# A graph network on one core: one-hots by src stored in 8 bits and loaded again, dense fronts further ahead, transposes of the next block first

**Trace summary.** How to read it: one execution, slowest core, us unless ns; L and a number is a source line. 1 busy time by engine, 2 the same in 40 slices (tenths; PEclk the granted TensorE clock), 3 DMA queues, 4 the chain that set the end, 5 groups by cost and what they waited for, 6 DMA issues and landing times.

```text
span 10234.1 us, 185993 instructions
## 1 busy us (share of the span) xinstructions
PE 6644.4 (65%) x46642; PEld 5928.3 (58%) x46642; DVE 6362.2 (62%) x14404; ACT 3417.6 (33%) x8867; POOL 5079.3 (50%) x4833
## 2 busy tenths in 40 slices
PE   7899999800079997655556655566535566666665
PEld 6799999800079997554445554455524555445555
DVE  8899994300066665555666656666567666676656
ACT  0011110000067786333681116811149411681111
POOL 0047778877734445774017750077600577217750
PEclk5555555555589998887898877988869888898886
DMA  9987775566689998776597774977819877997770
GB/s 384 391 247 184 187 184 121 127 157 160 151 264 320 321 324 258 192 192 122 223 363 217 220 165 187 379 217 217 190 44 395 272 215 215 287 363 215 217 168 13
DMA packets 1567394, 2320.66 MB, mean 227 GB/s; under 512 B 974517, under 2 KB 1046057, under 8 KB 1567321
## 3 DMA queue, kind: packets, MB, share of 16 engines
q1 hardware_dynamic: 1227608, 1356.73, 39.2%
q0 software_dynamic: 292608, 911.36, 32.6%
q10 hardware_dynamic: 47104, 51.75, 2.3%
HBM read 1328.55 MB, written 986.78 MB: 226 GB/s over the span
## 4 chain that ended last, share of the span: by engine, by line
POOL 22%; issue 20%; DMA 18%; PE 16%; DVE 15%; ACT 6%; DVEq 1%; ACTq 1%; POOLq 0%; SPq 0%
POOL by_src L578 10%; DMA ring<-gathered,gidx 8%; POOL ring L649 8%; PE ps L759 6%; DMA gathered<-ring 4%; POOL ring L633 4%; PE ps L837 3%; DMA rows<-by_src,gidx 3%; ACT ring L1075 3%; DMA frows<-by_src 2%; ACT hring L1085 2%; PE ps L752 2%; DVE mask L1315 2%; DVE ohj L1225 2%; DVE prod L1303 2%
## 5 line engine op out<-in xcount | busy, mean ns | idle before, releaser
L649 POOL DMA_INDIRECT ring<-gathered,gidx x2176 | 2304.2, 1059 | 2847.0 <-DMA gathered<-ring 2112.2
L578 POOL DMA_INDIRECT by_src<-prow,ppos x1562 | 1710.1, 1095 | 1105.1 <-DMA ppos<-pos 632.5
L987 ACT COPY gidx<-move 128x4 int32 (+1 forms) x816 | 158.5, 197 | 3723.0 <-DMA ring<-gathered,gidx 2385.6
L1392 DVE TENSOR_REDUCE red<-ps 128x256 f32<-128x768 f32 x680 | 650.1, 956 | 1125.4 <-PE ps L837 914.1
L1471 DVE CAST ring<-ps 128x384 bf16<-128x384 f32 x2176 | 1107.3, 552 | 349.5 <-PE ps L752 308.6
L752 PE MATMUL ps<-hring,oht_g 128*128 128x192 bf16 x8704 | 907.7, 246 | 581.8 <-ACT ring L1075 182.9
L752 PEld LDWEIGHTS ps<-hring,oht_g 128*128 128x128 fp8e4 x8704 | 658.5, 97 | 831.0 <-issue 796.3
L1075 ACT CAST ring<-ps 128x384 bf16<-128x384 f32 x2176 | 1127.9, 520 | 11.5 <-PE ps L752 11.4
L759 PE MATMUL ps<-frows,hring 128*128 128x193 f32 x4352 | 1005.9, 384 | 160.9 <-DMA frows<-by_src 128.3
L759 PEld LDWEIGHTS ps<-frows,hring 128*128 128x128 f32 x4352 | 878.4, 231 | 181.4 <-DMA frows<-by_src 133.0
L717 PE MATMUL ps<-snap,oht_e 98*128 98x98 f32 x3130 | 956.2, 445 | 0.0
(11 more groups left out here) (228 smaller groups left out, 12270.2 us busy)
## 6 DMA issues: line engine op xcount, KB each, us to landing
gathered<-ring SPq DMA_DIRECT2D x544, 768.0 KB, 6.2
by_src<-zeros SPq DMA_DIRECT2D x34, 6272.0 KB, 46.3
frows<-by_src SPq DMA_DIRECT2D x544, 392.0 KB
oht_g<-oht SPq DMA_DIRECT2D x544, 256.0 KB, 6.1
gathered<-got SPq DMA_DIRECT2D x136, 776.0 KB
prow<-in_edge_attr_n SPq DMA_DIRECT2D x284, 352.0 KB
bc<-tidrow ACTq DMA_DIRECT2D x313, 160.0 KB
prow<-in_edge_attr SPq DMA_DIRECT2D x142, 352.0 KB
```

What stands on the lines that cost most here:

```text
L578: pool.indirect_dma_start(out=table, out_offset=bass.IndirectOffsetOnAxis(ap=ppos[:, s, j:j + 1], axis=0), in_=prow[:, s, j, :], in_offset ...
L649: pool.indirect_dma_start(out=ring[:, c, :], out_offset=None, in_=gb, in_offset=offsets(g, c % 4)).then_inc(q.got[c], 16)
L1392: return dve.tensor_reduce(red[:, u, :, 0:D], sums_of(bank)[:, :, 0:HW].rearrange("p b (a d) -> p b d a", d=D), AX.X, ALU.add)
```

**Starting point.**

- median of 3 runs: 10247.38 us (10235.4 to 10252.48)
- profiled execution: 10235.93 us, span 10234.1 us
- busy share of the span: PE 65%, PE weight loads 58%, DVE 62%, ACT 33%, POOL 50%
- DMA: 2320.66 MB, mean 227 GB/s

**Computes.**

```python
def _demo_layer(h, src, dst, deg_pos, inv_deg, Wg, Wl, Ws, b):       # three times
    g = h @ Wg
    neigh_mean = segment_sum(h[dst], src, num_segments=n) * inv_deg[:, None]
    extra = neigh_mean @ Wl + h @ Ws
    return elu(g + deg_pos[:, None] * extra + b)
x = _layernorm(x + three_layers(x))
# last layer: h[dst] and three edge features, summed by node over both directions of each edge
target_vec = concatenate([node_feature[node_j], ef, et], axis=1)
neighbors_sum = relu(segment_sum(target_vec @ W1.T + b1, node_i))
out = concatenate([neighbors_sum, source_node_vec], axis=1) @ W2.T + b2
x = _layernorm(x + out)
```

**Patch.**

- Pass by src: ScalarE also copies the four one-hots of each group, as they are, to 8 bits, and they are stored to a new DRAM tensor; VectorE makes the next ones in that buffer only after the copy. The slots for outgoing data are two for each kind, where there were four of one kind.
- Sum passes of the three layers (`k == 1`): VectorE no longer makes the one-hots by src; the SP queue loads them, 256 KB for four blocks, when the sum that used the slot before is done. TensorE uses them as 8-bit weights. In all four sum passes the features' sums go round four PSUM banks, where they went round two.
- Dense parts of the layers: front and transposes of group i + 2 come ahead of the back of group i (before: of group i + 1).
- Last dense part: the first step of the finish of group i (`middle_of`) comes ahead of the front of group i + 1.
- Pass by dst: TensorE transposes block b + 1 ahead of the feature sum and pick of block b; one semaphore after the pick stands for both.

```diff
         # SP, pass by src and sums
+                        sp.wait_ge(q.ones, j + 1)
+                        sp.nop(nofuse=True)
+                        sp.dma_start(blocks(ones_d, 4 * j, 4, SL // 2), together(oht_g[:, 8 + at:12 + at, :])).then_inc(
+                            q.ones_out[g % 2], 16)
...
+                        if q.k == 1 and not last:
+                            sp.wait_ge(q.mm, f + 1)
+                            sp.nop(nofuse=True)
+                            ones(4 * i + (g + 4), g)
                         if not (last and g > 1):
                             sp.wait_ge(feat_mm, f + 1)
                             sp.nop(nofuse=True)
                             fetch(f + 2, g % 2)
         # PE, pass by dst
-                        turned(q, b, u, 2 + u, oh[:, c % 4])
+                        if not (last and c == TURN - 1):
+                            pe.wait_ge(q.oh, b + 2)
+                            if not first or c > 0:
+                                pe.wait_ge(q.oht, b)
+                            turned(3 - u, oh[:, (c + 1) % 4])
...
-                        feature_sum(u, ohf[:, u], rows[:, c % 8]).then_inc(q.mm, 1)
+                        feature_sum(u, ohf[:, u], rows[:, c % 8])
...
-                        pick(4 + 2 * u, oht[:, c % 8, :], hring[:, c % 8, :]).then_inc(q.gmm, 1)
+                        pick(4 + 2 * u, oht[:, c % 8, :], hring[:, c % 8, :]).then_inc(q.mm, 1)
         # PE, sums
-                        pe.wait_ge(q.oh, f + 1)
+                        if q.k == 1:
+                            pe.wait_ge(q.ones[g], 16 * i + (16 * q.i0 + 16))
...
-                        feature_sum(4 + u, fohf, frows[:, u]).then_inc(feat_mm, 1)
+                        feature_sum(4 + g, fohf, frows[:, u]).then_inc(feat_mm, 1)
         # PE, dense parts
-                turn(0, 0)
-                with pe.Fori(0, NGROUPS // 2 - 1) as half:
+                for u in range(2):
+                    turn(u, u)
+                for u in range(2):
+                    product(u, u, u)
+                    turn(2 + u, u)
+                with pe.Fori(1, NGROUPS // 2 - 1) as half:
                     for u in range(2):
-                        turn(2 * half + (u + 1), 1 - u)
                         product(2 * half + u, u)
+                        turn(2 * half + (u + 2), u)
         # ACT, pass by src, between place() and the copy of the transposed one-hots
+                        act.wait_ge(q.oh, j + 1)
+                        if not first or g > 1:
+                            act.wait_ge(q.ones_out[g % 2], 32 * i + 16 * (g // 2))
+                        act.nop(nofuse=True)
+                        act.copy(eight(oht_g[:, 8 + at:12 + at, :]).rearrange("p b (k n) -> p b k n", n=P),
+                                 oh_src[u].rearrange("p b n k -> p b k n"), saturate=False).then_inc(q.ones, 1)
         # DVE, pass by src, sums, dense parts, last part
+                    if not first:
+                        dve.wait_ge(q.ones, j - 1)
                     four(oh_src[u], 1, j).then_inc(q.oh, 1)
...
-                            if not (last and g > 1):
+                            if q.k == 2 and not (last and g > 1):
                                 ones(j + 2, u)
...
-                        front(2 * half + (u + 1), 1 - u)
+                        dve.wait_ge(q.tr, 2 * half + (q.c0 + u + 1))
+                        front(2 * half + (u + 2), u)
                         back(2 * half + u, u, half)
...
+                        middle_of(2 * half + u, u)
                         front(2 * half + (u + 1), 1 - u)
                         finish(2 * half + u, u)
```

More of the change, by code:

```diff
@@ L98, in build @@
         oht_d = {k: nc.dram_tensor(f"oht{k}", (P, NB * SL // 2), BF16).ap() for k in (1, 2)}
+        ones_d = nc.dram_tensor("ones1", (P, NB * SL // 2), BF16).ap()
         tidrow = nc.dram_tensor("tidrow", (KEYC // LANES + 1, LANES * P), BF16).ap()
@@ L206, in build @@
         oh_src = [oh_0, four_one_hots(frows[:, :, :, :].rearrange("p u k w -> p (u k w)").bitcast(BF16)[:, 0:4 * SL])]
-        foh = oht_g[:, 8:10, :].rearrange("p s w -> p (s w)").rearrange("p (n k) -> p n k", k=K)
+        foh = {1: oh_s[:, 0], 2: oht_g[:, 8:10, :].rearrange("p s w -> p (s w)").rearrange("p (n k) -> p n k", k=K)}
         red = sb("red", [P, 2, 4, D + 1])
@@ L282, in __init__ @@
                     self.hc = sem(f"{name}_hc")
-                    self.gmm = sem(f"{name}_gmm")
                     self.g = sem(f"{name}_g")
@@ L290, in __init__ @@
                     self.red = sem(f"{name}_red")
+                    self.ones = sem(f"{name}_ones")
+                    self.ones_out = [sem(f"{name}_ones_out{s}") for s in range(2)]
         spread_load = [sem(f"spread_load{s}") for s in range(4)]
@@ L311, in build @@
         sum_oh = sem("sum_oh")
+        sum_ones = [sem(f"sum_ones{s}") for s in range(4)]
         sum_red = sem("sum_red")
@@ L325, in __init__ @@
             def __init__(self, number, k):
-                self.k, self.q0, self.n0 = k, number * NQ, number * NB
+                self.k, self.q0, self.n0, self.i0 = k, number * NQ, number * NB, number * NI
                 self.f0, self.g0 = number * NQ, (number + 2) * NI
+                self.ones = sum_ones
                 self.idx, self.got, self.oh = sum_idx, sum_got, sum_oh
@@ L475, in body @@
                     for g in range(4):
-                        j = 4 * i + g
+                        j, at = 4 * i + g, g % 2 * 4
                         sp.wait_ge(q.oht, j + 1)
                         sp.nop(nofuse=True)
-                        sp.dma_start(blocks(oht_d[1], 4 * j, 4, SL // 2), together(oht_g[:, 4 * g:4 * g + 4, :])).then_inc(
+                        sp.dma_start(blocks(oht_d[1], 4 * j, 4, SL // 2), together(oht_g[:, at:at + 4, :])).then_inc(
                             q.out[g], 16)
+                        sp.wait_ge(q.ones, j + 1)
+                        sp.nop(nofuse=True)
+                        sp.dma_start(blocks(ones_d, 4 * j, 4, SL // 2), together(oht_g[:, 8 + at:12 + at, :])).then_inc(
+                            q.ones_out[g % 2], 16)
                 loop(sp, body)
@@ L505, in spread @@
                     sp.wait_ge(wide_s.out[g], 16 * NI)
+                for h in range(2):
+                    sp.wait_ge(wide_s.ones_out[h], 16 * (NQ // 2))
                 for g in range(4):
@@ L514, in fetch, with ones @@
                     sp.dma_start(frows[:, u, :, :].rearrange("p k w -> p (k w)"), clears[:, f, :]).then_inc(feat_row[u], 16)
+                def ones(j, g):
+                    sp.dma_start(together(oht_g[:, 4 * g:4 * g + 4, :]), blocks(ones_d, 4 * j, 4, SL // 2)).then_inc(
+                        q.ones[g], 16)
                 def body(i, last):
@@ L524, in features @@
                     fetch(q.f0 + u, u)
+                if q.k == 1:
+                    sp.wait_ge(spread_mm, q.n0 + NB)
+                    for g in range(4):
+                        ones(g, g)
                 with sp.Fori(0, NI - 1) as i:
@@ L741, in _, with turned @@
                         moves(8 * m + u, u % 4)
-            def turned(q, b, u, bank, one_hots):
+            def turned(bank, one_hots):
                 to = ps[:, bank, :].bitcast(BF16)
@@ L747, in turned @@
                     mm = pe.transpose(to[:, k * P:(k + 1) * P], one_hots[:, :, k], ident_bf[:, :])
-                mm.then_inc(q.tr, 1)
+                return mm
             def pick(bank, one_hots, parts):
@@ L763, in wide_by_dst, with body @@
             def wide_by_dst(q):
-                def body(i, first):
+                def body(i, first, last=False):
                     for c in range(TURN):
                         b, u = TURN * i + c, c % 2
-                        pe.wait_ge(q.oh, b + 1)
-                        if not first or c > 1:
-                            pe.wait_ge(q.oht, b - 1)
-                        turned(q, b, u, 2 + u, oh[:, c % 4])
+                        if not (last and c == TURN - 1):
[3 more added lines that the diff above has]
+                            turned(3 - u, oh[:, (c + 1) % 4])
                         pe.wait_ge(q.ohf, b + 1)
@@ L780, in body @@
                         pe.nop(nofuse=True)
-                        pick(4 + 2 * u, oht[:, c % 8, :], hring[:, c % 8, :]).then_inc(q.gmm, 1)
-                loop(pe, body)
+                        pick(4 + 2 * u, oht[:, c % 8, :], hring[:, c % 8, :]).then_inc(q.mm, 1)
+                pe.wait_ge(q.oh, 1)
+                turned(2, oh[:, 0]).then_inc(q.tr, 1)
+                body(0, True)
+                with pe.Fori(1, NI - 1) as i:
+                    body(i, False)
+                body(NI - 1, False, True)
             def wide_by_src(q):
@@ L829, in body @@
                         f, u = 4 * i + (q.f0 + g), g % 2
-                        pe.wait_ge(q.oh, f + 1)
+                        if q.k == 1:
```

(107 more changed lines are left out.)

**After the run.** Run time went down by 1.8%.

The changed kernel takes 10060.36 us (median of four executions, 10059.55 to 10068.73) against 10245.68 us (median of four): 185 us less, ratio 0.9822 with a 95% interval of 0.9805 to 0.9839. Its profiled execution has a span of 10057.7 us.

What follows compares the result with a forecast made beforehand. The prediction took the stages to run one after another, each saving counting in full: dense 126 + last part 55 + sums 100 - pass by src 35 = 246 us less, so 10,000 us, range 9,900 to 10,120.

Steps and rivals of the forecast that it cites:

- Pass by src: In the pass by src, ScalarE's second cast of about 2 us costs 0.25 us a group, 136 groups: plus 35 us.
- Sums: Three sum passes: without VectorE's one-hots GpSimd's gathers take 0.07 us less, 38 us a pass, 114 us; 100 us kept.
- the added loads: Sum passes: 35 MB a pass more lift the DMA share from 0.76 to about 0.9; of 114 us, 100 us kept.
- Dense layers: Dense parts: fronts two groups ahead end VectorE's 3.78 us wait; 3 us off each of 14 groups, three layers: 126 us.
- Last part: Last dense part: the next front covers transpose, copy and product of the finish; about 4 us times 14, 55 us less.
- Pass by dst: Pass by dst: TensorE is busy 1077 of 1135 us at full clock, so the new order gives little: 0.
- The slower end: One-hot loads delay feature rows: sums 408 us more, pass by src 95 us, beyond dense gains: 10,570 us; slower 0.07.
- the stages run one after another: Whole kernel: stages follow one another, so each saving counts in full.

**Why the prediction was right in its range and wrong most of all in one term.**

The main cause of the outcome, 10060 us against 10246 us: shorter waits and shorter gathers give about 350 us, and a longer round trip in the pass by src takes 169 us back. The forecast of 10,000 us with a range of 9,900 to 10,120 us held the time; its sum (246 us less) was 61 us larger than what was measured. That the range held is in part luck: one term missed by 134 us, and larger gains than forecast in the dense layers (32 us), the sums (34 us) and the pass by dst (20 us) made up for much of it. With the other terms as forecast, that one term alone would have put the time near 10,135 us, outside the range.

- **Pass by src: forecast 35 us more, measured 169 us more. This is the step that failed.** It put the second cast of ScalarE, 2.0 us, at 0.25 us for each group of four blocks without adding up the round trip; measured were 1.24 us a group. In the trace that trip is 13.69 us for two groups: 4.0 us on ScalarE from the arrival of a gather (a copy of places, two casts, then the indices of a later gather), 0.9 us until GpSimd starts, 4.7 us for four gathers, 4.1 us from the end of the last to the next arrival. That is 6.8 us a group; GpSimd alone needs about 5.4 (an estimate: four gathers at the 1.35 us each that they take in the sum passes before). The cast did not add work to a busy engine: ScalarE is busy 542 of 950 us. It stood in the way of 0.2 us of indices. With the indices written ahead of the casts, everything else kept, the stage took 789.4 us, not 956.4, and the kernel 9909.85 us.
- **Sums: forecast 114 us in three passes, less 14 us for the added loads; measured 134 us.** The reading was that VectorE's compares of 128x2048 lengthen GpSimd's gathers, which pace these passes. It held: the mean gather fell from 1043 to 955 ns, 0.09 us where 0.07 was forecast, and with those compares put back for no reader the passes went from 735, 735 and 733 to 781, 790 and 793 us. The page "SBUF — State Buffer" of the Trainium skill, section "Who interferes with whom", states that a VectorE instruction with two inputs in SBUF contends with a GpSimd instruction that reads SBUF. The trace agrees for the compares of two inputs of 128x2048, 1.22 us each: 56 of 130 gathers beside them took over 1 us, all 56 among the 77 that started while a compare was running. In the changed kernel 14 of 86 gathers beside compares of 128x512 did so too. Beside the additions of 0.23 us in the same pass, which also read two SBUF tiles, none of 75 gathers took over 1 us, so there the trace doesn't show it. With the loads left out, so that the sums are of the wrong edges, the passes were 4, 8 and 5 us shorter: 17 us, close to the 14 us kept back.
- **Dense layers: forecast 126 us (3 us a group), measured 158 us (3.8 us a group).** The reading was that VectorE waits for a product that stands behind the next front. It held: these waits went from 183 us in the 42 groups to 6.2 us, all of it in the first group of each layer. The forecast was small because it took 3 us from the one wait of 3.78 us that it had read; the mean was 4.4 us.
- **Last part: forecast 55 us (4 us a group), measured 39 us (2.8 us a group).** VectorE's waits for the last product fell from 84.9 to 12.3 us in the 14 groups, but the step that was moved ahead meets new waits for the first products, 40.1 us where it had 5.8. The forecast took the old wait to be covered and left out what the moved step waits for.
- **Pass by dst: forecast 0, measured 20 us less in this trace.** TensorE is busy nearly all of the time there. Its idle time ahead of the feature sums fell from 36.6 to 20.4 us (first line of before, second of after, the pass without its ends):

```profile
L759 PE MATMUL ps<-rows,ohf 128*128 128x193 f32 x4243 | 824.7, 338 | 36.6 <-ACT ohf L998 35.9
```

```profile
L781 PE MATMUL ps<-rows,ohf 128*128 128x193 f32 x4269 | 818.1, 335 | 20.4 <-ACT ohf L1035 19.3
```

The same code took 1114.8 to 1128.6 us in the four traces that have it, against 1134.8 us in the one of before, so 6 to 20 us is what can be said.

- No run puts the dense parts, the last part or the pass by dst back alone; what is said of them rests on the waits in the two traces and on stages that hardly overlap.
- **The slower end** (loads and feature rows late in one queue, 1 us more for each group of the sums) did not come about: the loads made the passes 4 to 8 us longer.
- That the stages run one after another, so that savings add up, held: the spread passes moved by at most 1.7 us and the one sum pass that kept its one-hots by 1.0 us.

**What to carry to other kernels.**

When work is added to an engine that is idle half of the time, don't price it by its busy time: follow the loop that goes through it (arrival, this engine's list, the next issue, the next arrival), add up its pieces, and look at what small thing stands behind the new work in program order. Instructions that release another engine, such as 0.2 us of indices, belong ahead of long ones whose results are needed later. And where one engine paces a stage, look at which instructions of another run beside its long cases. Here VectorE did not set the pace of the sums, and taking its long compares out of them still made each 40 to 49 us shorter.

**What the runs showed of the hardware.**

An indirect gather issued by GpSimd takes 0.95 us on its engine. Beside a VectorE compare of two bf16 inputs of 128x2048 in SBUF (1.22 us) it matters in the trace which of the two started first. Of 77 gathers that started while the compare was running, 56 took over 1 us, up to 1.93 us, and these ended 0.82 us (median) after the compare. Of 53 that were running when the compare started, none took over 1 us, and the compare took 1.22 us either way. Compares of 128x512 (0.42 us) lengthened fewer: 14 of 86 took over 1 us, up to 1.19 us. Beside the other VectorE instructions of the pass no gather took over 1 us.

35 MB more in a pass of about 735 us, at a DMA share of 0.87, made the pass 4 to 8 us longer.
